# One row queue per expert for all sixteen batches of a routed mixture-of-experts block, instead of one for the first twelve and one for the last four

### What does this kernel compute?

```python
x = L0_attn_x                              # (16, 512, 128) fp32
xn = layernorm(x)
s = recurrent_mixer(xn)                    # projections, causal taps, a scan, gates
logits = flat(xn) @ Wr                     # 8192 rows, 8 experts
top_vals, top_idx = top_k(logits, 2)       # each row goes to two experts
rw = softmax(top_vals)
# for every (row, chosen expert):
h = silu(row @ Wg[e]) * (row @ Wu[e])      # 128 -> 512
eo = (h @ Wd[e]) / sqrt(12)                # 512 -> 128
out = sum over the two experts of rw * eo
x = x + s * silu(out)
```

### Which lines change?

There is one set of queues. Stages 0, 1 and 2 give the full tiles that they fill (16, 48 and 88 in all). A further round then takes what is left of the first twelve batches, with each expert's begun tile; these 15 tiles (88 to 102) are filled up with rows of the last four batches. The remaining rows make tiles 103 to 134. So 135 tiles stand for 142, in 17 iterations for 18. The 16 mixer iterations stay. Because of the mixed tiles, the rows of the last four batches must be in DRAM before tile 88 is fetched, where it was tile 103; their choice, places and table are worked out beside iterations 3 to 6 for 4 to 6, and GpSimd writes them in quads (groups of four tiles) 10 to 15 for 12 to 19. The table has one round more. Eight blank writes go away, and the other eight stand between the row writes. The combination of the first twelve batches begins one quad earlier.

```diff
     STAGE_B = (3, 4, 5, 4)
     NSTAGES = len(STAGE_B)
     B0 = [sum(STAGE_B[:s]) for s in range(NSTAGES + 1)]
-    PARTS = ((0, 1, 2), (3,))
-    PART_OF = [n for n, stages in enumerate(PARTS) for _ in stages]
-    PB0 = [B0[stages[0]] for stages in PARTS] + [B]
-    LAST_STAGE = [stages[-1] for stages in PARTS]
     RT = [S * n for n in STAGE_B]
     RT_MAX = max(RT)
-    CAP = (8192, 4096)
-    assert all((PB0[n + 1] - PB0[n]) * T + P <= CAP[n] for n in range(len(PARTS)))
-    def tiles_by(s):
-        pairs = TOPK * S * (B0[s + 1] - PB0[PART_OF[s]])
-        return pairs + E - 1 if s in LAST_STAGE else (pairs - E + 1) // 8 * 8
-    PT0 = [sum(tiles_by(s) for s in LAST_STAGE[:n]) for n in range(len(PARTS) + 1)]
-    TILE0 = [0] + [PT0[PART_OF[s]] + tiles_by(s) for s in range(NSTAGES)]
+    FIN_IN = B0[3]
+    CAP = 16384
+    assert B * T + P <= CAP
+    ROUNDS = ((0, False), (1, False), (2, False), (2, True), (3, True))
+    NROUNDS = len(ROUNDS)
+    def tiles_by(s, begun):
+        pairs = TOPK * S * B0[s + 1]
+        return pairs + E - 1 if begun else (pairs - E + 1) // 8 * 8
+    TILE0 = [0] + [tiles_by(*r) for r in ROUNDS]
     TILES = TILE0[-1]
     ITERS = -(-TILES // 8)
     COLS = 8 * ITERS
     QUADS = -(-TILES // QT)
+    FIRST_TILE = TILE0[:NSTAGES] + [TILES]
...
-    LATE_CHOICE, LATE_PLACE, LATE_TABLE = (0, 4), (1, 5), (0, 2, 6)
+    LATE_CHOICE, LATE_PLACE = (0, 3), (1, 4)
...
+    LATE_TABLE = {0: (1, 0, TABLE_STEPS), 2: (2, 0, TABLE_STEPS), 5: (3, 0, 2 * ROUND_STEPS),
+                  6: (3, 2 * ROUND_STEPS, 2 * TABLE_STEPS)}
...
-    FIN_QUAD = -(-PT0[1] // QT) + 1
+    FIN_QUAD = -(-TILE0[4] // QT)
...
-    sorted_x = [nc.dram_tensor(f"sorted_x{n}", [E * CAP[n] + BLANKS * P, REC], F32,
-                               kind="Internal").ap() for n in range(len(PARTS))]
-    y_tok = [nc.dram_tensor(f"y_tok{n}", [TOK_ROWS + (E + BLANKS) * P, D], F32,
-                            kind="Internal").ap() for n in range(len(PARTS))]
+    sorted_x = nc.dram_tensor("sorted_x", [E * CAP + BLANKS * P, REC], F32, kind="Internal").ap()
+    y_tok = nc.dram_tensor("y_tok", [TOK_ROWS + (E + BLANKS) * P, D], F32, kind="Internal").ap()
...
-        ROW_QUADS = ((0, (TILE0[1] - 5) // QT), (2 * LATE_PLACE[0] + 2, (TILE0[2] - 5) // QT),
-                     (2 * LATE_PLACE[1] + 2, (TILE0[3] - 21) // QT))
+        ROW_QUADS = ((0, (FIRST_TILE[1] - 5) // QT),
+                     (2 * LATE_PLACE[0] + 2, (FIRST_TILE[2] - 5) // QT),
+                     (2 * LATE_PLACE[1] + 2, (FIRST_TILE[3] - 21) // QT))
...
             def stage_scattered(s):
                 sp.wait_ge(s_scb, B0[s + 1])
-                sp.wait_ge(s_te, s + 1)
-                if s in LAST_STAGE:
-                    sp.wait_ge(s_blk[PART_OF[s]], 16 * E)
-                    sp.wait_ge(s_empty, 16 * len(PARTS))
+                sp.wait_ge(s_te, s + 1 if s < NSTAGES - 1 else NROUNDS)
+                if s == NSTAGES - 1:
+                    sp.wait_ge(s_blk, 16 * E)
+                    sp.wait_ge(s_empty, 16)
...
             def y_in(b):
-                n = part_of(b)
-                if n == 0:
-                    sp.wait_ge(s_ysb, RING_FREE + -(-PT0[1] // QT))
-                    if b >= SLOTS:
-                        sp.wait_ge(s_out[b % SLOTS], 16 * (b // SLOTS))
-                first = (b - PB0[n]) * T * TOPK
+                for n in range(2):
+                    sp.wait_ge(s_ys[n], 16 * QT * len(range(n, FIN_QUAD, 2)))
...
-                first, end, part = TILE0[s], TILE0[s + 1], PART_OF[s]
+                first, end = FIRST_TILE[s], FIRST_TILE[s + 1]
...
+                    sorted_x, bass.IndirectOffsetOnAxis(ap=rows[:, k, t:t + 1], axis=0),
                     records[:, t, :], None).then_inc(s_sc[b % 2], 16)
+                each = STAGE_B[-1] * S * TOPK // E
+                if b >= B0[-2] and n % each == each - 1:
+                    scatter_blank((n - B0[-2] * S * TOPK) // each)
                 if (n + 1) % (S * TOPK) == 0:
                     if b not in B0:
                         confirm_batch(b - 1)
                     if b + 1 in B0:
                         confirm_batch(b)
-                    if b + 1 in PB0:
-                        scatter_blanks(part_of(b))
-            def scatter_blanks(n):
-                for e in range(E):
-                    pool.indirect_dma_start(
-                        sorted_x[n], bass.IndirectOffsetOnAxis(ap=blank_at[:, n, e:e + 1], axis=0),
-                        blank[:, e, :], None).then_inc(s_blk[n], 16)
+            def scatter_blank(e):
+                pool.indirect_dma_start(
+                    sorted_x, bass.IndirectOffsetOnAxis(ap=blank_at[:, e:e + 1], axis=0),
+                    blank[:, e, :], None).then_inc(s_blk, 16)
...
+            def round_tiles(r, n):
+                s, also_begun = ROUNDS[r]
+                before_e = filled[:, r - 1, :] if r else filled_0
+                n0 = ends[:, r - 1:r] if r else none
+                at_ = E * r
...
-                                              scalar1=float(P - 1 if s in LAST_STAGE else 0),
+                                              scalar1=float(P - 1 if also_begun else 0),
...
+            FIND = ((0, TILE0[1], 0, 1), (TILE0[1], TILE0[2], 0, 2), (TILE0[2], TILE0[3], 1, 3),
+                    (TILE0[3], TILE0[4], 2, 5), (TILE0[4], COLS, 4, 5))
+            def find_places(r, n):
+                a, end, first, last = FIND[r]
+                tiles, low = end - a, E * first
+                high = E * last + (1 if r == NROUNDS - 1 else 0)
+                m = high - low
+                begun = y01[:, cmp_at:cmp_at + tiles * m].rearrange("p (i m) -> p i m", i=tiles)
+                assert tiles * m <= 6 * RT_MAX * E
...
+            def table(s, n):
+                rounds = [s] if s < NSTAGES - 1 else [s, s + 1]
+                if n < ROUND_STEPS * len(rounds):
+                    round_tiles(rounds[n // ROUND_STEPS], n % ROUND_STEPS)
+                else:
+                    n -= ROUND_STEPS * len(rounds)
+                    find_places(rounds[n // FIND_STEPS], n % FIND_STEPS)
...
                 elif it in LATE_TABLE:
-                    for m in range(TABLE_STEPS * at_ // of, TABLE_STEPS * (at_ + 1) // of):
-                        table(LATE_TABLE.index(it) + LATE_S - 1, m)
+                    s, first, last = LATE_TABLE[it]
+                    for m in range(first + (last - first) * at_ // of,
+                                   first + (last - first) * (at_ + 1) // of):
+                        table(s, m)
```

More of the change, by code:

```diff
@@ L59, in recurrent_moe_block @@
     FIRST_FREE = ((0, 1, 2, 3, 4, 5, 6, 7, 8, 10), (11, 12, 13, 14, 15, 17, 18, 19, 21, 22, 25, 29))
-    CHOICE_STEPS, PLACE_STEPS, TABLE_STEPS = 13, 13, 21
+    CHOICE_STEPS, PLACE_STEPS, ROUND_STEPS, FIND_STEPS = 13, 13, 10, 11
+    TABLE_STEPS = ROUND_STEPS + FIND_STEPS
+    LATE_TABLE = {0: (1, 0, TABLE_STEPS), 2: (2, 0, TABLE_STEPS), 5: (3, 0, 2 * ROUND_STEPS),
+                  6: (3, 2 * ROUND_STEPS, 2 * TABLE_STEPS)}
     BLANKS = E - 1
@@ L68, in recurrent_moe_block @@
     TO, CODE, WEIGHT = D, D + 1, D + 3
-    FIN_IN = PB0[-2]
     BATCH_ROWS = S * TOPK * D
-    TOK_ROWS = max(PB0[n + 1] - PB0[n] for n in range(len(PARTS))) * T * TOPK
+    TOK_ROWS = B * T * TOPK
     RING = 16
@@ L115, in recurrent_moe_block @@
         tile_no = sb("tile_no", [P, COLS])
-        blank_at = sb("blank_at", [P, len(PARTS), E], U32)
+        blank_at = sb("blank_at", [P, E], U32)
         lane = sb("lane", [P, 1])
@@ L183, in recurrent_moe_block @@
         to_i = scratch(NS + E + BLANKS + COLS + 1).bitcast(I32)
-        SEGS = E * NSTAGES + len(PARTS)
-        queue, filled = scratch(NSTAGES, E), scratch(NSTAGES, E)
-        queue_0, filled_0 = scratch(len(PARTS), E), scratch(len(PARTS), E)
+        SEGS = E * NROUNDS + 1
+        queue, filled = scratch(NSTAGES, E), scratch(NROUNDS, E)
+        queue_0, filled_0 = scratch(E), scratch(E)
         base_e, ends_e, diff_e = (scratch(E) for _ in range(3))
         seg_first, seg_to = scratch(SEGS), scratch(SEGS)
-        seg_step = scratch(2 * E + 1)
-        ends = scratch(NSTAGES)
-        part_0 = scratch(len(PARTS))
+        seg_step = scratch(3 * E + 1)
+        ends = scratch(NROUNDS)
+        none = scratch(1)
         ints_e = scratch(E).bitcast(I32)
         place_no, ints_no = scratch(COLS), scratch(COLS).bitcast(I32)
-        def seg_at(s):
-            return E * s + PART_OF[s]
         XT, GP, UP, HT, YP, MA, MB, MC = range(8)
@@ L218, in recurrent_moe_block @@
         s_empty = sem("blank_tiles_stored")
-        s_blk = [sem(f"blank_rows_scattered_{n}") for n in range(len(PARTS))]
+        s_blk = sem("blank_rows_scattered")
         s_w = [sem(f"expert_loaded_{n}") for n in range(E)]
@@ L286, in recurrent_moe_block @@
         s_xb = [sem(f"x_back_loaded_{n}") for n in range(SLOTS)]
-        s_f0, s_fsi, s_f, s_fin = ([sem(f"{name}_{n}") for n in range(len(PARTS))]
```

(142 more changed lines are left out.)

14 lines of the change are left out of this document (5 added, 9 removed).

### What did one profiled run look like?

One profiled execution on the slowest core, in us unless ns is written; L12 is line 12 of the kernel. 1 busy time (PEld: TensorE's weight loads), 2 busy tenths in 40 slices (PEclk: granted clock), 3 DMA queues, 4 the chain that ended last, 5 costly groups with the idle time before them and its releaser, 6 DMA issues.

```text
span 639.2 us, 14419 instructions
## 1 busy us (share of the span) xinstructions
PE 584.6 (91%) x3610; PEld 507.2 (79%) x3611; DVE 515.4 (81%) x1165; ACT 403.0 (63%) x902; POOL 385.5 (60%) x352
## 2 busy tenths in 40 slices
PE   0986999999999999999999999999999999898970
PEld 0876788888888888888888888888888878786960
DVE  7779778798969788988787878878787878988535
ACT  3787567565656585757575756675766666564642
POOL 2377677767878768556566658534333445758660
PEclk9999999999999999999999999999999999999995
DMA  8992321222222212212121212111111422545546
GB/s 191 328 289 55 87 73 55 71 56 65 60 64 57 69 48 74 56 47 57 49 57 46 63 38 68 42 37 33 37 37 38 166 67 73 170 148 171 174 140 197
DMA packets 69045, 58.42 MB, mean 91 GB/s; under 512 B 10401, under 2 KB 59681, under 8 KB 68993
## 3 DMA queue, kind: packets, MB, share of 16 engines
q1 hardware_dynamic: 59840, 38.64, 22.6%
q0 software_dynamic: 9152, 19.13, 9.2%
HBM read 33.48 MB, written 24.26 MB: 90 GB/s over the span
## 4 chain that ended last, share of the span: by engine, by line
PE 60%; DVE 9%; issue 3%; ACT 1%; DMA 1%; POOL 0%; SPq 0%; DVEq 0%; POOLq 0%; ACTq 0%
PE bank L1666 14%; PE bank L1477 11%; PE bank L1479 11%; PE bank L1478 11%; PE bank L1656 7%; PE bank L1595 4%; DVE acc_gates L1293 3%; PE bank L1625 2%; DVE work L1431 1%; DVE vpad L1300 1%; DVE chl L1323 1%; PE bank L1549 1%; DMA dn_w<-y_tok 1%; DVE w_slot L1397 1%; DVE y L1463 0%
## 5 line engine op out<-in xcount | busy, mean ns | idle before, releaser
L645 POOL DMA_INDIRECT y_tok<-work,to_row x142 | 165.0, 1162 | 142.0 <-ACT work L849 116.5
L606 POOL DMA_INDIRECT sorted_x<-xn,rows x128 | 139.3, 1088 | 49.3 <-issue 38.1
L1293 DVE SCALAR_TENSOR_TENSOR acc_gates<-vpad,params,acc_gates 128x512 f32<-128x512 f32 (+1 forms) x192 | 157.9, 823 | 1.1
L1666 PE MATMUL bank<-dn_w,hid_t 128*128 x1136 | 150.5, 275 | 1.0 <-ACT work L849 0.7
L1666 PEld LDWEIGHTS bank<-dn_w,hid_t 128*128 128x128 f32 x1136 | 138.0, 192 | 1.8 <-issue 1.4
L1477 PE MATMUL bank<-gu_w,xhl 128*128 x284 | 126.8, 446 | 6.0 <-DVE work L1431 3.6
L882 ACT ACTIVATE hid_t<-bank 128x512 f32<-128x512 f32 x142 | 84.6, 596 | 71.5 <-PE bank L1656 69.9
L1431 DVE TENSOR_TENSOR work<-work,bank 128x512 f32<-128x512 f32 x142 | 97.0, 683 | 21.4 <-PE bank L1479 12.0
L1479 PE MATMUL bank<-gu_w,xhl 128*128 x284 | 112.7, 397 | 0.0
L1478 PE MATMUL bank<-gu_w,xhl 128*128 x284 | 111.7, 393 | 0.0
L1368 DVE TENSOR_TENSOR xhl<-bank,xhl 128x128 fp32r<-128x128 f32 x142 | 40.5, 285 | 67.0 <-ACT xhl L840 66.6
(11 more groups left out here) (164 smaller groups left out, 910.4 us busy)
## 6 DMA issues: line engine op xcount, KB each, us to landing
work<-sorted_x SPq DMA_DIRECT2D x142, 66.5 KB, 2.0
y<-y_tok SPq DMA_DIRECT2D x12, 512.0 KB, 5.5
xn<-in_L_attn_x_dram SPq DMA_DIRECT2D x8, 512.0 KB, 6.9
y<-in_L_attn_x_dram SPq DMA_DIRECT2D x16, 256.0 KB, 3.2
out_dram<-y SPq DMA_DIRECT2D x12, 256.0 KB, 2.3
y_tok<-work,to_row POOLq DMA_INDIRECT x142
gu_w<-in_L_ffn_Wg_dram SPq DMA_DIRECT2D x8, 256.0 KB, 6.8
gu_w<-in_L_ffn_Wu_dram SPq DMA_DIRECT2D x8, 256.0 KB, 6.3
```

Source lines behind the costliest of these rows:

```text
L606: pool.indirect_dma_start(sorted_x[part_of(b)], bass.IndirectOffsetOnAxis(ap=rows[:, k, t:t + 1], axis=0), records[:, t, :], None).then_in ...
L645: pool.indirect_dma_start(y_tok[0 if t < PT0[1] else 1], bass.IndirectOffsetOnAxis(ap=to_row[:, t:t + 1], axis=0), y_ring[:, t % RING * D: ...
L1293: V.scalar_tensor_tensor(out=a, in0=vpad[:, c, k:k + T], scalar=dww_c[:, c * K + k:c * K + k + 1], in1=a, op0=ALU.mult, op1=ALU.add).then_ ...
L1666: last = mm(banks[YP][:, 0:D], hid_t[:, par, n * P:(n + 1) * P], dn_w[:, bass.ds(w + n * D, D)], start=(n == 0), stop=(n == HB - 1))
```

### How fast was the old version?

| what | before |
|---|---|
| median of 3 runs | 641.34 us (641.16 to 641.47) |
| the profiled execution, its own time | 641.24 us |
| its span in the profile | 639.2 us |
| mean granted TensorE clock, share of full | 0.988 |
| TensorE (PE) busy | 584.6 us, 91% |
| VectorE (DVE) busy | 515.4 us, 81% |
| ScalarE (ACT) busy | 403.0 us, 63% |
| GpSimd (POOL) busy | 385.5 us, 60% |
| tiles | 142, with 1136 transposed down products, 8 each |
| indirect DMAs by GpSimd | 128 of rows to queues (1088 ns each), 142 of results (1162 ns each), 16 of blank rows |

### Faster or slower?

The edit saved 2.6% of the run time.

The changed kernel takes 625.08 us (median of 4 runs, 624.39 to 625.36) against 641.4 us (median of 4 runs of the kernel before); the ratio is 0.9741, with a 95% interval of 0.9728 to 0.9754, so 16.3 us less. The profiled execution took 625.36 us itself, with a span of 623.6 us (639.2 before) and a mean granted clock of 0.985.

A forecast was written before the change was run, and what follows sets the result against it. The prediction took the kernel to be bound by the tiles, with TensorE busy 19.19 us of 19.40 at their end. It summed 641.3 - 19.9 + 3.0 = 624.4 us, range 619.5 to 629.5.

The forecast's parts named there:

- Seven tiles at the pace of the end: At the kernel's end, where no mixer runs: dropping seven tiles saves 7 x 2.84 = 19.9 us, all on the chain.
- The rows of the last batches come in time: GpSimd's writes in six quads: the last four batches' rows must be written before tile 88; lateness was the strongest way to slower.
- The rival case: GpSimd before tile 88: 64 slow writes take 126 us against about 105, TensorE waits, about 647 us; chance of slower 0.03.
- 1.5 us given back beside the mixer: Beside the mixer: two more products with s on busy VectorE and one more table round in iterations 5 and 6 cost 1.5 us.
- 1.5 us given back behind the last tile: At the end: last addition of x ahead of three result writes, x reloads overlapping the last four batches' first loads, cost 1.5 us.

### Why was the prediction right, and which of its terms were off?

**The main cause.** The kernel is faster because it works through 135 tiles instead of 142, and the seven that went are those at the end, which had no mixer beside them. The last tile ended 19.65 us earlier in the profile (601.28 for 620.93 us). With seven empty tiles put behind the changed kernel's 135, and all else of the change left in, the time went from 625.08 to 642.78 us, beside 641.68 us for the kernel before. So the rest of the change, taken together, carries no gain.

**Seven tiles at the pace of the end, 19.9 us: right.** A tile was priced by the distance of two tiles at the end of the kernel before, 2.84 us. From tile 128 to the last tile the changed kernel took 20.5 us less (21.20 for 41.69 us), and the seven tiles put back took 20.7 us. The average over the run, 541 us / 142 = 3.8 us, would have given 26.7 us. It is too much because the mixer's work, sixteen iterations of it, is the same in both and only finds fewer tiles beside it.

**The rows of the last batches come in time: right.** The rival case was that those rows, wanted 15 tiles earlier, hold up TensorE. The last row write starts at 323 us in the trace after, and tile 88 is fetched from 385.5 us on; tiles 84 to 88 took 12.48 us there and 12.46 us before. GpSimd had the room: while TensorE went from tile 40 to tile 64, GpSimd was busy 74.4 us of 95.4, and 59.4 us of 93.0 in the kernel before. The rival had been given 105 us for these 24 tiles, which is too long, and 1.97 us for each write, where the row writes took 1.09 us on average.

**1.5 us given back beside the mixer, for a longer tile table and for two more products of the combination there: too much, at +0.18 us.** The two products did come to lie there, eight of twelve ahead of the mixer's last causal tap on VectorE, for six before. In the stretch of the table and the earlier routing something was lost: at tile 60 the changed kernel lay 2.2 us behind, counted from tile 0. But 0.9 us of it came back at tiles 80 to 84 and 1.1 us at tiles 112 to 116, where the combination now begins at another place beside the mixer (18.58 us for 19.69). What made the loss and the two returns was not isolated.

**1.5 us given back behind the last tile, for an addition ahead of the last writes and for reloads of x: too little, at 4.0 us.** The cause named was the right one: the combination of the first twelve batches moved up by four tiles and the end by seven. GpSimd's last addition of x ended 7.7 us ahead of the last result write in the kernel before (613.55 for 621.21) and right before the last three writes in the changed one, so the last write came 1.52 us later after its tile. That alone is the whole allowance. Mis-sized, and misplaced, was the second half. The four reloads of x for the last four batches, 256 KB each, are issued at 600.8 to 603.3 us, while the last result writes go out at 600.5 to 603.1 us, and the last write took 4.21 us instead of 2.29 us until the loads behind it could start. With the reloads left out this was 2.30 us and the kernel took 622.94 us; with the last two combined batches' additions, reloads and stores left out too, the last write was issued 0.27 us after its tile and the kernel took 621.4 us. In both runs 0.55 us of the gain comes from waits of VectorE that go with the reloads, so the two causes together are worth some 2.9 of the 4.0 us. The rest, mostly longer waits of VectorE for the first rows, stays open. In the other direction, the kernel before with its combination one quad later, and nothing else changed, took 23.87 us behind its last tile instead of 18.25. The prediction had set the reloads against the first loads of the last four batches' rows; they met the last writes. The Trainium skill, "DMA: Bandwidth & Descriptors", section "Issuing engines are not separate DMA queues", says that transfers started by different engines run on the same 16 DMA engines and interleave; the trace agrees, with 4.21 us from GpSimd's last write to the loads beside SyncE's reloads and 2.30 us without them.

**The sum.** 19.9 less 3.0 was forecast, 16.9 us; 16.3 us was measured. In the two profiles the parts are 20.5 us less, then 0.2, 4.0 and 0.65 us more (the last for tile 0, where two kernels alike up to there differ by 0.54 us), 15.6 us in all. The two small terms missed in opposite directions, 1.3 us too much and 2.5 us too little, and the seven tiles gave 0.6 us more than forecast: that the total is closer than its parts is luck.

### What carries over to other kernels?

Price work that is dropped at the pace of the stretch that gets shorter, not at the average: here 2.84 us a tile where the average was 3.8 us. When the end of a long stage moves, look at what is timed by that end and at what is timed by something else; here the side work moved four tiles and the end seven, and its stores and reloads ran into the last writes. A transfer that nobody waits for soon can still set the end when it runs beside one that somebody waits for. With the reloads some 19 us ahead of the last write, the write took 2.30 us until its loads, and beside them 4.21 us; to issue them behind it was not tried.

### What did the runs show of the hardware that was not expected?

GpSimd's plain additions stop some of VectorE's instructions. In the trace after, VectorE and GpSimd in order of time (two views):

```profile
536.72 0.69 DVE L1359 TENSOR_TENSOR y<-y,xn 128x512 f32<-128x512 f32 x1
...
537.52 1.78 DVE L1291 SCALAR_TENSOR_TENSOR acc_gates<-vpad,params,acc_gates 128x512 f32<-128x512 f32 x1
539.22 0.68 DVE L1429 TENSOR_TENSOR work<-work,bank 128x512 f32<-128x512 f32 x1
```

```profile
537.48 1.27 POOL L651 TENSOR_TENSOR y<-y 128x512 f32<-128x512 f32 x1 [4.40 <-DVE y L1359]
538.71 3.42 POOL L644 TENSOR_TENSOR y<-y 128x512 f32<-128x512 f32 x2
```

The mixer's tap, whose two tensors lie in SBUF, took 1.78 us beside GpSimd's addition. Over the trace after, from 100 us on, the taps that overlapped no GpSimd addition had a median of 0.75 us, with or without an indirect DMA beside them, and the 22 that did overlap one had a mean of 1.67 us; the longest, 4.22 us, stood against two sums and a bias addition that followed one another without a gap. The product of the hidden rows (L1429), which has one input in PSUM, took a median of 0.68 us beside an addition and 0.69 us without. The Trainium skill, "SBUF — State Buffer", section "Who interferes with whom", has this rule: "A DVE instruction with two SBUF inputs contends with a GpSimd instruction that reads SBUF", and says that the order of issue decides who blocks. The trace agrees on both kinds of instruction. On the order it settles nothing, as the longest tap is recorded 0.04 us ahead of the first of the sums that it waited through (498.47 and 498.51 us). Nor does this explain the 3.73 us that the kernel before gained on its last tile when one step of the combination left the stretch beside the mixer: from tile 112 to tile 128 the 24 taps took 25.1 us there and 24.2 us in the kernel before. That gain stays open.
